# A pairwise-attention tower: normalisation of one softmax stage after the next product, a full step 29, another bank for the last output product

## What was changed

Three edits. Step 29 of the last tile becomes a full step. The normalisation of the open stage, which stood at the end of step 29 on VectorE, now stands behind the product of step 30. The third MLP layer of part T3 writes bank 0 of `x_ps` instead of bank 1, and no longer waits for ScalarE's copy of part T01.

```diff
@@ -111,7 +111,7 @@
 FULL_AT = ((0, 1, 2, 9, 15, 17, 25, 28),
            (1, 12, 16, 17, 25, 28),
            (1, 12, 16, 17, 25, 28),
-           (1, 13, 16, 17, 25, 28, 31))
+           (1, 13, 16, 17, 25, 28, 29, 31))
 
@@ -329,7 +329,7 @@
         def layer3_psum(part):
             n = MLP_PARTS[part][1] - MLP_PARTS[part][0]
-            return x_ps[0:1, 1, 0:n]
+            return x_ps[0:1, 0 if part == T3 else 1, 0:n]
 
@@ -734,7 +734,7 @@
             def mlp_layer3(part):
                 pe.wait_ge(h2_ready, C2 * (part + 1))
-                if part > T2:
+                if part == T01:
                     pe.wait_ge(y_ready, part)
@@ -1128,6 +1128,8 @@
                 product(n)
                 if n - 1 in STAGE_END and STAGE_END[n - 1] == OPEN_STAGE:
                     row_max(OPEN_STAGE)
+                if n - 2 in STAGE_END and STAGE_END[n - 2] == OPEN_STAGE:
+                    normalise(OPEN_STAGE)
@@ -1143,8 +1145,6 @@
                 if not FULL[n - 1]:
                     add_halves(n - 1)
-                if n - 1 in STAGE_END and STAGE_END[n - 1] == OPEN_STAGE:
-                    normalise(OPEN_STAGE)
```

## The computation

```python
e = jnp.stack([tbl_f[ids[:, f]] for f in range(33)], axis=1)        # (512, 33, 128)
row, col = np.triu_indices(33, k=1)
inner = e[:, row] * e[:, col]                                       # (512, 528, 128)
fm = jax.nn.relu(jnp.einsum('bpd,ad->bpa', inner, attn_W) + attn_b)
scores = jnp.einsum('ba,bpa->bp', gnn_feature, fm)
attn = jax.nn.softmax(scores, axis=1)
attn_output = jnp.einsum('bp,bpd->bd', attn, inner) * 100.0
h = jnp.concatenate([gnn_feature, attn_output, gnn_feature], axis=1)
h = jnp.maximum(h @ W_top1 + b_top1, 0.0)
h = jnp.maximum(h @ W_top2 + b_top2, 0.0)
y = h @ W_top3                                                      # (512, 1)
```

## Baseline

| what | us |
|---|---|
| median of 3 runs | 614.67 |
| lowest and highest | 612.42, 615.21 |
| the profiled execution | 614.8 |
| its span | 613.0 |
| PE busy | 598.1 (98%) |
| DVE busy | 573.3 (94%) |
| ACT busy | 492.3 (80%) |
| POOL busy | 223.6 (36%) |

### Profiler output for the unedited kernel

The page is one execution under the profiler, slowest core; times in us unless marked ns, Lnnn a source line. Parts: engine busy times, 40 slices in busy tenths (PEclk is TensorE's granted clock), DMA queues, the critical chain, the costliest instruction groups (busy, mean ns, idle before and its releaser), DMA issues.

```text
span 613.0 us, 25166 instructions
## 1 busy us (share of the span) xinstructions
PE 598.1 (98%) x10858; PEld 373.6 (61%) x10858; DVE 573.3 (94%) x961; ACT 492.3 (80%) x1068; POOL 223.6 (36%) x215
## 2 busy tenths in 40 slices
PE   7999999999999999999989999999999999999997
PEld 5555555555578565555558866655555666556465
DVE  5899999999999999999989999999999999999863
ACT  3888888888998777988979777888999877887741
POOL 7778887853223533233314453221201011011010
PEclk9999999999999999999999999999999999999999
DMA  3221311140721117000081111300041011510130
GB/s 102 72 76 50 97 32 37 33 33 16 26 32 26 30 30 28 21 15 16 19 31 24 31 30 32 26 15 6 3 11 13 13 18 18 14 17 15 9 27 8
DMA packets 69681, 17.66 MB, mean 29 GB/s; under 512 B 65521, under 2 KB 66817, under 8 KB 69570
## 3 DMA queue, kind: packets, MB, share of 16 engines
q1 hardware_dynamic: 63122, 6.79, 13.9%
q0 software_dynamic: 4256, 8.68, 6.5%
q10 hardware_dynamic: 2192, 0.57, 0.4%
HBM read 14.10 MB, written 1.92 MB: 26 GB/s over the span
## 4 chain that ended last, share of the span: by engine, by line
PE 66%; DVE 20%; ACT 6%; issue 5%; DMA 1%; POOL 1%; ACTq 0%; POOLq 0%
PE x_ps L575 52%; DVE inner L905 10%; DVE fm L919 7%; ACT rel L838 5%; PE s_ps L604 5%; PE s_ps L596 3%; PE m_ps L655 3%; PE m_ps L647 1%; DVE attn_out L1016 1%; DVE pooled L1009 1%; DMA band_scratch<-late_attn 1%; POOL rows L469 1%; DVE e_t L996 0%; PE m_ps L714 0%; DMA rows<-in_table,idx 0%
## 5 line engine op out<-in xcount | busy, mean ns | idle before, releaser
L575 PE MATMUL x_ps<-inner,attn_w_t 128*32 128x264 f32 x8192 | 486.0, 387 | 7.3 <-DVE inner L905 4.8
L838 ACT ACTIVATE rel<-x_ps,shift,size 128x264 f32<-128x264 f32 x808 | 386.2, 582 | 72.0 <-PE x_ps L575 65.6
L575 PEld LDWEIGHTS x_ps<-inner,attn_w_t 128*32 128x32 f32 x8192 | 274.2, 110 | 185.6 <-DVE inner L905 16.9
L905 DVE TENSOR_TENSOR inner<-e_t 128x1056 f32<-128x1056 f32 x256 | 314.4, 1268 | 1.1 <-PE x_ps L575 1.0
L469 POOL DMA_INDIRECT rows<-in_table,idx x128 | 149.3, 1167 | 208.1 <-PE s_ps L604 155.2
L919 DVE SCALAR_TENSOR_TENSOR fm<-rel,turn_sign 128x264 f32<-128x264 f32 x404 | 185.5, 508 | 13.1 <-ACT rel L838 12.0
L835 ACT ACTIVATE rel<-x_ps,ab 128x264 f32<-128x264 f32 x216 | 92.0, 486 | 21.6 <-PE x_ps L575 17.7
L497 POOL TENSOR_TENSOR band<-band 128x192 f32<-128x192 f32 (+2 forms) x39 | 34.3, 879 | 117.9 <-DMA band<-band_scratch 117.4
L604 PE MATMUL s_ps<-fm,diag 128*32 128x264 f32 x808 | 69.0, 386 | 0.0
L604 PEld LDWEIGHTS s_ps<-fm,diag 128*32 128x32 f32 x808 | 30.4, 110 | 15.9
L655 PE MATMUL m_ps<-band,rows 128*32 128x132 f32 x896 | 35.3, 276 | 0.0
(11 more groups left out here) (91 smaller groups left out, 135.4 us busy)
## 6 DMA issues: line engine op xcount, KB each, us to landing
band<-band_scratch SPq DMA_DIRECT2D x128, 18.4 KB, 1.8
rows<-in_table,idx POOLq DMA_INDIRECT x128, 2.8
band_scratch<-attn SPq DMA_DIRECT2D x16, 64.0 KB
band_scratch<-rows SPq DMA_DIRECT2D x1, 784.0 KB, 5.5
w<-in_W_top ACTq DMA_DIRECT2D x2, 256.0 KB, 3.5
w<-in_W_top SPq DMA_DIRECT2D x1, 512.0 KB, 4.1
gnn_h<-in_gnn_halves SPq DMA_DIRECT2D x1, 384.0 KB
band<-band_scratch SPq DMA_DIRECT2D x24, 12.2 KB, 1.9
```

Of the source, the lines that this page charges most:

```text
L575: mm = pe.matmul(strip(x_ps[:, bank, 0:HALF], c), weights, inner[:, slot, h if FULL[n] else c // 2, q, :], start=True, stop=True)
L838: act.activation(rel[:, n % 2, q, h, :], x_ps[:, 2 * (q % 2) + h, 0:HALF], ACT.Relu, bias=shift[:, h, b:b + 1], scale=size[:, h, b:b + 1]) ...
L905: dve.tensor_tensor(inner[:, n % 2, h, :, :].rearrange("p q (i k) -> p q i k", k=HALF_HOPS), flat(e, at, [[P * WIDE, P], [WIDE, QUADS], [1 ...
```

## A guess before measuring

VectorE was taken to set the pace in the last three steps, then the open stage's chain to TensorE; 1.1 us later less 0.55 us saved gave about 0.5 us longer: 615.1 us, range 613.0 to 616.9.

## Timing with the edit

Slower: a run takes 0.57% more time than it did.

| | kernel before | changed kernel |
|---|---|---|
| median of 26 runs each, us | 614.1 | 617.5 |
| lowest and highest | 611.04, 616.59 | 614.29, 621.38 |
| ratio | | 1.0057 (95% interval 1.0041 to 1.0073) |
| the profiled execution | 614.8 | 616.4 |
| its span | 613.0 | 614.6 |

The changed kernel is 0.57% slower, about 3.5 us. The single runs of the two kernels overlap, but the interval of the ratio lies wholly above 1.

The account below looks back on a forecast made before the run.

Parts of the forecast that it names:

- a sum of 0.5 us: Whole program: 1.1 us of later `attn` reaching the end, less 0.55 us saved at the last third layer; 0.1% longer.
- the later weights: Open stage's chain to TensorE: of the 1.6 us by which `attn` comes later, about 1.1 us reach the end.
- VectorE idles for the exponential, and the change fills that hole: Last three steps: VectorE idles 1.4 us for ScalarE's exponential; with the hole filled, product 30 starts about 2.3 us sooner.
- TensorE's loop ends under 1 us sooner: Loop end: product 30 starts sooner, but TensorE gets four more score matmuls, so its loop gains under 1 us.
- `attn` comes 1.6 us later: VectorE: product (2.35 us), reduction and weighting (0.6 us) now precede the normalisation, against 1.4 us of idle time removed.
- Store and load follow rigidly, and so add nothing: Open stage after `attn`: store, load, fold and first pooled set shift with `attn`, by about 1.6 us.
- an unlikely case: Open stage's load meets late rows' stores in one queue, delaying final bands: near 618.8 us; chance of slower 0.06.
- The sooner end of the loop is lost in TensorE's wait: TensorE before the first pooled set: the loop's gain of under 1 us vanishes in its wait for the fold.
- 0.48 us of slack ahead of the final stage's pooling: TensorE waits 0.48 us for the late bands before pooling the final stage, absorbing part of the 1.6 us delay.
- The last third layer saves 0.55 us: Program end: the last third layer no longer waits 0.56 us for ScalarE's copy, saving about 0.55 us.
- The full step 29: Step 29 of the loop: VectorE loses four joining operations, and TensorE gets four more score matmuls.

## Looking back

### Why the prediction was wrong

The forecast was 615.1 us, from 613.0 to 616.9, as a change too small to measure, by a sum of 0.5 us (1.1 for the later weights, less 0.55 for the last layer). The changed kernel took 617.5 us against 614.1, ratio 1.0057 (1.0041 to 1.0073).

**The main cause of the outcome** is the new place of the open stage's normalisation, behind product 30. Moved alone, it made the kernel before 0.31% slower (1.0031, 1.0011 to 1.0051); with it moved back and the rest of the change kept, the kernel was no slower than before (0.9989, 0.9971 to 1.0007). Its price has two large parts. `attn`, counted from the start of step 29's matmuls, ends at 5.09 us instead of 3.25, and the fold and the pooling wait for it. And TensorE, which ran through without a gap, stands idle for 2.3 to 5.3 us and then works at half its clock for a while: 48 pooling matmuls took 2.87 us instead of 1.57, and the stretch up to the final stage's pooling took 1.3 to 2.0 us longer. A third, smaller part, of 0.8 to 1.0 us in two pairs of traces, is longer transfers. On one chip, the changed kernel took 619.0 us, with the wait filled by matmuls that nobody reads 617.2, and with only the last layer's bank changed 615.0.

**Point by point.**

- *VectorE idles for the exponential, and the change fills that hole.* Right: the 1.43 us of idle time went, and product 30 began 2.3 us sooner.
- *TensorE's loop ends under 1 us sooner.* Too small: the last scores began 13.28 us after the start of step 29's matmuls instead of 14.84, or 1.56 us sooner. Nearly all of it is the move's; with the move alone it was 13.42.
- *`attn` comes 1.6 us later.* Mis-sized by a little: 1.84 us. The move by itself delays `attn` by 1.51 us, to 4.76 us from the start of step 29's matmuls. The sum left out what the full step adds to it: a copy of the window on VectorE (0.16 us, of which half is hidden) and 0.29 us of idle time ahead of the write of `attn`, together 0.32 us.
- *Store and load follow rigidly, and so add nothing.* Half right. With the move alone and with the move undone, on one chip, the fold moved by 1.68 us for 1.67 us of `attn`. But in the first pair of traces (the kernel before and the changed one) GpSimd's fold moved by 2.67 us for 1.84 of `attn`, so that the transfers added 0.83 us where the sum had nothing. Of this 0.44 us is the store, which differed by as much between kernels on one chip without any order; the load is what grew each time. On the chips with a longer store it took 4.3 to 5.2 us in the changed kernel (with fillers too) against 3.9 to 4.15 wherever the normalisation was early. There the loop's end and the load's start had moved towards each other: the first store of the late rows (the weights of the final stage) went out 0.7 to 1.3 us behind the load, where before it went out after the load had landed. The forecast had named this meeting, but in one queue, as a danger to the late rows and as part of an unlikely case; the store that came first was issued by ScalarE, the load by the sync engine, and it was the open stage's own load that paid. That the meeting is the reason was not tried by itself; it rests on these traces: where the normalisation was late but the stores came 2.5 us or more behind the load, it took 3.9 to 4.1 us.
- *The sooner end of the loop is lost in TensorE's wait.* This is the step that failed. The wait was seen, and its consequence for the matmuls behind it was put at nothing. It is not free: in the first trace of the changed kernel a wait of 4.12 us was followed by about 3 us at granted clock 0.50, and cost 1.36 us between the first pooled set and the final stage's (8.34 us against 6.98 of work before). On another chip a wait of 5.31 us was followed by 0.50 for all of the next 4 us and cost 2.01 us; with the wait filled on that chip the clock stayed at 1.00 and the cost was gone. So what the loop gained was not only lost, it made the wait longer.
- *0.48 us of slack ahead of the final stage's pooling.* Right for the trace it was read from, and used up. On a chip whose store took 12.2 us even the kernel with the early normalisation had none.
- *The last third layer saves 0.55 us.* Mis-sized: 0.72 us, in every trace with the new bank (9.17 instead of 9.89 us to the end). The wait of 0.56 was read, and that the two copies then come back to back was not. With the bank alone the ratio was 0.9984 (0.9963 to 1.0006), so this gain rests on the traces.
- *The full step 29* gives the loop nothing: with it and the new bank, and the normalisation left early, the last scores began 14.97 us after the start of step 29's matmuls against 14.84. Only beside the late normalisation does it do a little harm, the 0.32 us of `attn` above.

The forecast's sum with the measured terms of the first pair of traces is 1.84 for `attn`, 0.83 for longer transfers, 1.36 for the clock, less 0.48 of slack and 0.72 for the bank. This gives 2.83 us, which is what the traces differ by. The two terms that the forecast had at nothing are 2.19 us together. The timed runs differ by about 3.5 us, and where the rest comes from stays open. 23 of the 28 runs with a record had a mean clock of 0.994 or lower, that trace 0.997; but the mean doesn't tell whether the wait's low spell was longer in them, or another low spell near the start of the program, which that trace hadn't, came on top.

The Trainium skill, "TensorE: Matmul & The Clock Gate", section "What's actually happening", has the gate at two states alone, 1.2 and 2.4 GHz. The traces agree: single microseconds inside a spell read 0.50, those outside 1.00, and values between stand only at its edges. Its section "HAM oscillation — how this bites in real kernels" tells of a kernel that waits for a DMA between groups of matmuls and begins each group cold; the tail of this kernel agrees, with one wait and one cold group.

The Trainium skill, page "DMA: Bandwidth & Descriptors", section "Issuing engines are not separate DMA queues", says that transfers issued by different engines run on the same 16 DMA engines and interleave. The rows agree as far as they go: the load was issued by the sync engine and the first store that came into it by ScalarE, and the load grew from 4.15 to 4.92 us.

### What to carry to other kernels

Before an operation is moved behind another to fill idle time, follow its result to its last reader: here 1.4 us of idle VectorE were traded for a later start of a chain of store, load, fold and pooling that had 0.5 us of slack. Filling a hole on one engine can open one on the next, and a wait on TensorE is not priced by its length alone: look at the granted clock of the stretch behind it, since the busy share there stays at 1.00. Where the clock is to be held with filler matmuls, their number must fit the wait as it is on every chip: fillers that left 2.15 us of it gained nothing (1.0053 against 1.0045 without), and on the chip with the shortest store 18 of them ran 1.7 us past the fold and put off the pooling by that much.

### What the runs showed of the hardware

- In the tail of the program the granted clock was 0.50 behind waits of 2.15, 2.31, 4.12, 4.96 and 5.31 us, and stayed at 1.00 behind waits of 0.81 and 0.91 us, and in the loop of the kernel before behind one of 1.52 us. In the longest wait it fell already before the wait ended (0.60 on average over 596 to 598 us); the stretch of 6.9 us of work behind it took 8.2 to 8.9 us in all five cases.
- The length of the wait alone doesn't decide it. Near the start of the program TensorE waits for gathered rows, in all ten traces. Behind waits of 1.58, 2.14, 2.22 and 2.25 us the clock stayed at 1.00; behind others of 1.33, 1.62, 1.90, 2.04 and 2.16 us it was 0.50 for a while between 12 and 18 us, and so it was behind one of 0.71 us with a second of 1.15 us after it. The kernel before first, then the one with only the last layer's bank changed: the matmuls with their wait, and the stretch from 15 to 20 us, with the granted clock as the third number from the end.

```profile
12.26 0.55 PE L610 MATMUL m_ps<-ident,rows 128*128 128x128 f32 x3 [2.22 <-DMA rows<-in_table,idx]
15.00:20.00 5.00, 5.00 (x96) 2.96 (x92) 4.68 (x9) 5.00 (x12) 4.09 (x4) 1.00 0.23 56
...
12.09 0.55 PE L610 MATMUL m_ps<-ident,rows 128*128 128x128 f32 x3 [1.33 <-DMA rows<-in_table,idx]
15.00:20.00 5.00, 5.00 (x73) 3.25 (x69) 2.69 (x6) 3.68 (x9) 3.78 (x5) 0.77 0.16 42
```

- So the whole-run clock doesn't tell which part was slow: the kernel with only the bank changed had a mean of 0.997, with 0.89 and 0.77 in the stretches from 10 to 15 and from 15 to 20 us and 1.00 in the tail; the changed kernel's first trace had 0.997 too, with 1.00 there and its low spell in the tail.
- The same store of the open stage, 132 KB in pieces of 32 bytes and less, took 10.6 to 10.8 us on one chip in three kernels, 12.1 us on a second in two, and 12.0 to 12.5 us on a third in three. That is as large as the effects under study, so kernels were compared within a chip where they could be.
